# Two-layer decoder on eight cores: the stores of the second half's position scores, cut at row 16 in place of row 1

## The edit

The first piece of the second half's store has 16 rows in place of one, and the second piece starts at row 16 and has 112 rows in place of 127. The order of the issues, their waits and the bytes in all stay.

```diff
+        EDGE = 16
...
-                sp.dma_start(rows[HALF * u + u:HALF * u + HALF], padded[u:128, g, :, :].rearrange("p c j -> p (c j)")
+                first = EDGE if u else 0
+                sp.dma_start(rows[HALF * u + first:HALF * u + HALF], padded[first:128, g, :, :].rearrange("p c j -> p (c j)")
                              ).then_inc(S[f"x2_stored{u}{g}"], 16)
...
-            def first_row(g):
+            def first_rows(g):
...
-                sp.dma_start(rows[HALF:HALF + 1], padded[0:1, g, :, :].rearrange("p c j -> p (c j)")
+                sp.dma_start(rows[HALF:HALF + EDGE], padded[0:EDGE, g, :, :].rearrange("p c j -> p (c j)")
                              ).then_inc(S[f"x2_stored1{g}"], 16)
...
-            first_row(0)
-            first_row(1)
+            first_rows(0)
+            first_rows(1)
             load(0, 0)
-            first_row(2)
+            first_rows(2)
             load(0, 1)
-            first_row(3)
+            first_rows(3)
             load(0, 2)
             load(0, 3)
```

## The program it belongs to

```python
def rel_shift(x):
    b, h, q, k = x.shape
    x = jnp.pad(x, ((0, 0), (0, 0), (0, 0), (1, 0)))
    x = x.reshape(b, h, k + 1, q)[:, :, 1:, :].reshape(b, h, q, k)
    return x
q, k, v = proj(query, Wq, bq), proj(key, Wk, bk), proj(val, Wv, bv)
scores1 = jnp.einsum('bhqd,bhkd->bhqk', q + r_w_bias[None, :, None, :], k)
rel = (pos_enc[0, :kL] @ Wk + bk).reshape(kL, H, hd).transpose(1, 0, 2)
scores2 = rel_shift(jnp.einsum('bhqd,hkd->bhqk', q + r_r_bias[None, :, None, :], rel))
scores = (scores1 + scores2) / scale
scores = jnp.where(mask == 1, jnp.float32(-1000000000.0), scores)
attn = jax.nn.softmax(scores, axis=-1)
```

## The kernel as it stood

| what | value |
|---|---|
| time, median of 3 runs | 246.54 us (245.97 to 247.72) |
| the profiled execution's own time | 246.13 us |
| its span on the slowest core, core 7 | 244.3 us (other cores 238.4 to 243.8) |
| granted TensorE clock of core 7, mean | 0.677 |
| busy: TensorE, VectorE, ScalarE, GpSimd | 129.4, 116.2, 78.4, 53.9 us |
| share of the chain that ended last: SyncE's queue at L287; DMA of `rel` | 22%; 15% |

### Its profile

How to read it: one execution, slowest core, us unless ns; L and a number is a source line. 1 busy time by engine, 2 the same in 40 slices (tenths; PEclk the granted TensorE clock), 3 DMA queues, 4 the chain that set the end, 5 groups by cost and what they waited for, 6 DMA issues and landing times.

```text
span 244.3 us, 3074 instructions; the slowest of 8 cores (238.4 to 244.3 us)
## 1 busy us (share of the span) xinstructions
PE 129.4 (53%) x1077; PEld 77.8 (32%) x1077; DVE 116.2 (48%) x319; ACT 78.4 (32%) x165; POOL 53.9 (22%) x95
## 2 busy tenths in 40 slices
PE   6589688659997400000000008673737774797581
PEld 3355454324566200000000005452513533463240
DVE  1597789841677340000000006973576654806673
ACT  0667466671244200000000002364014332361831
POOL 5204532764003520000000000393300001000511
PEclk9979858755589755555555556997558755557979
DMA  7840004855000000000007411000000000000000
GB/s 152 138 158 3 0 3 174 177 170 176 26 25 28 26 25 26 26 25 26 25 26 147 142 44 75 3 3 0 0 0 0 4 0 0 0 4 0 3 0 21
DMA packets 4105, 11.47 MB, mean 47 GB/s; under 512 B 377, under 2 KB 1402, under 8 KB 4090
## 3 DMA queue, kind: packets, MB, share of 16 engines
q1 hardware_dynamic: 4090, 11.27, 16.8%
HBM read 6.93 MB, written 4.34 MB: 46 GB/s over the span
## 4 chain that ended last, share of the span: by engine, by line
SPq 22%; PE 20%; DMA 16%; DVE 12%; issue 6%; ACT 6%; POOL 5%; POOLq 0%; DVEq 0%; ACTq 0%
SPq L287 22%; DMA rel<-scores_x 15%; PE ps L584 3%; PE ps L496 3%; DVE max_parts L1332 2%; PE ps L566 2%; POOL w L456 2%; ACT padded L1096 1%; PE ps L662 1%; PE ps L616 1%; PE ps L624 1%; PE ps L666 1%; PE ps L489 1%; ACT padded L1033 1%; PE ps L524 1%
## 5 line engine op out<-in xcount | busy, mean ns | idle before, releaser
L1323 DVE CUSTOM_DVE_ANT_0 rel_sum<-rel,ps 128x256 f32<-128x256 f32 x32 | 17.9, 618 | 61.4 <-DMA rel<-scores_x 57.6
L553 PE MATMUL ps<-columns,rel 128*128 128x128 f32 x64 | 11.1, 325 | 64.0 <-DMA rel<-scores_x 62.9
L553 PEld LDWEIGHTS ps<-columns,rel 128*128 128x128 f32 x64 | 9.5, 214 | 64.8 <-DMA rel<-scores_x 63.2
L1009 ACT ACTIVATE probs<-ps 128x512 f32<-128x512 f32 x48 | 26.0, 595 | 11.5 <-PE ps L566 11.4
L1062 ACT ACTIVATE rel<-ps 128x128 f32<-128x128 f32 x2 | 0.6, 277 | 69.0 <-PE ps L658 69.0
L1332 DVE TENSOR_REDUCE max_parts<-ps 128x4 f16<-128x1024 f32 x16 | 19.2, 1226 | 3.8 <-PE ps L524 3.7
L371 POOL TENSOR_TENSOR rstd<-var_eps,mhalf 128x1 f32<-128x1 f32 x10 | 5.6, 557 | 65.9 <-DVE var_eps L1347 65.9
L584 PE MATMUL ps<-probs,v_aug 128*32 128x128 f32 x384 | 19.6, 348 | 0.8 <-ACT probs L1009 0.6
L449 POOL TENSOR_TENSOR fp_value<-fp_value,fp_magic 128x352 f32<-128x352 f32 x1 | 0.9, 942 | 70.0 <-DVE fp_magic L1394 70.0
L524 PE MATMUL ps<-k_stack,q_stack 64*128 64x256 f16 x96 | 11.3, 329 | 9.4 <-DVE q_stack L1271 3.5
L584 PEld LDWEIGHTS ps<-probs,v_aug 128*32 128x32 f32 x384 | 12.3, 135 | 4.8 <-ACT probs L1009 2.0
(11 more groups left out here) (241 smaller groups left out, 263.0 us busy)
## 6 DMA issues: line engine op xcount, KB each, us to landing
rel<-scores_x SPq DMA_DIRECT2D x8, 512.0 KB, 5.4
scores_x<-padded SPq DMA_DIRECT2D x4, 514.0 KB, 6.8
scores_x<-padded SPq DMA_DIRECT2D x4, 510.0 KB
w_ffn<-dram_w_ffn SPq DMA_DIRECT2D x1, 560.0 KB, 11.8
in_x<-dram_in_x SPq DMA_DIRECT2D x1, 512.0 KB, 6.4
w<-dram_w SPq DMA_DIRECT2D x1, 512.0 KB, 8.4
in_a<-dram_in_a SPq DMA_DIRECT2D x1, 325.5 KB, 3.4
in_y<-dram_in_y SPq DMA_DIRECT2D x1, 256.0 KB, 9.3
```

The lines of the kernel that those rows point to most:

```text
L553: pe.matmul(shifted_place(p, j, c), rel[:, u, g, HALF * c:HALF * c + HALF, j], ident, start=(j == 2 * p and c == 0), stop=False, is_transp ...
L1009: act.activation(probs[:, u, h:h + 2, :, :].rearrange("p h c t -> p (h c t)"), ps[:, SHIFT_BANK + p, :], ACT.Exp).then_inc(S["exp"], 1)
L1323: dve.tensor_tensor_reduce(rel_sum[:, j % 2, :], rel[:, u, g, :, j], ps[:, j // 2, (j % 2) * T:(j % 2) * T + T], 1.0, -3.0e38, ALU.add, AL ...
```

## Measured

Run time went down by 23.9%.

The changed kernel takes 189.22 us (median of 4 runs, 186.38 to 189.97) against 246.99 us (median of 4) for the kernel before. The ratio is 0.761, with a 95% interval of 0.753 to 0.769: 24% less time. Two of the four runs, 189.50 and 189.97 us, fell in a slower state that some executions of any kernel show, and the ratio leaves them out.

A forecast was written before the change was run, and what follows sets the result against it. It took SyncE's DMA queue, held by 127-row stores on one engine from about 57 to 146 us, as the bound. Removing 59.3 us of compute idle time from 246.5 gave 187.2; it predicted 187.5 us, range 182 to 194.

The forecast's parts named there:

- What bounds the kernel: From about 57 to 146 us, SyncE's DMA queue, held by four 127-row stores on one of 16 engines at 25 GB/s.
- Duration of a store: Second half's stores, split in 16 and 112 rows: each should take 2.6 to 3 us instead of 20.5, at 176 GB/s.
- What is gained is the idle time and not the store time: Between VectorE's last work at 88.56 us and the transpose ending at 148.32, now about 89.0: 59.3 us saved, not 82.
- Everything behind moves as a block: All work after the transpose that waited for the load moves up together, so 246.5 less 59.3 gives 187.2 us.
- The clock: Behind the removed pause the granted clock may differ; 4 to 6 us allowed either way.
- The way it could have been slower: Second half's stores: pieces short of 128 partitions use one engine, 82 us in all, loads held up, 249 us; slower 0.02.
- The sum: Whole kernel: 246.5 less 59.3 is 187.2 us; 187.5 us predicted, range 182 to 194.

## Review

### Why the prediction was right

The main cause, shown: the stores of 127 rows ran on one of the 16 DMA engines, and each of 112 rows runs on all of them. With one row less in the first piece (15 and 113 rows) the kernel took 239.72 us against 247.61 us before; with the 127 rows kept behind a single row, but cut in 112 and 15, it took 188.75 us; with 126 rows 188.38 us; with 123 rows, which 3 divides, 196.06 us and a DMA share of 0.19 to 0.21. The number of engines follows the divisors of the row count: the count of packets under 512 bytes, 377 before, rises by exactly what one for each engine of each piece asks for, in all five kernels (497 with 16 and 112 rows, 433 with 15 and 113, 433 with 2 and 126, 401 with 5 and 123, 497 with 1, 112 and 15). The Trainium skill, "DMA: Bandwidth & Descriptors", section "Why a DMA increments its semaphore by 16 and not by 1", states this rule: for a DMA issued as here, the largest number up to 16 that divides the slowest dimension of both sides, with 127 partitions as an example of one engine. The traces agree at 127, 113 and 123 rows (shares 0.06, 0.06 and 0.19), and at 126 rows, where the count of small packets is that of 14 engines (16 would give 441).

Point by point:

- What bounds the kernel. The prediction took the pause of about 57 to 146 us for one DMA engine's work, from 25 GB/s at a share of 0.06. Right: with 16 engines the share is 0.92 to 1.10 from 62 to 80 us, and the pause is gone. It misread one row on the way: it gave 11.3 us to the issue of the first of the four stores, where the trace has 0.32 us for the first and 11.3, 20.5 and 20.5 us for the next three. No term of its sum uses this.
- Duration of a store. It gave 2.6 to 3 us for one store, and about 80 us for the first awaited load, 90 us for the last, from 176 GB/s. That was not the rate at which stores run: it is the mean of a stretch in which the engines were busy for 0.51 of the time. In the changed kernel they moved 220 GB/s on average from 56 to 80 us, and nearly all was done at 80 us; one store of 112 rows took 13.1 us from issue to landing (median), as stores and loads share the engines. The step was mis-sized to the safe side, and this cost nothing, since the compute engines no longer wait for a load.
- What is gained is the idle time and not the store time. The four stores on one engine were 82 us; the prediction took only what lay between VectorE's last work and the transpose that needs it, and said 59.3 us. The transpose ended at 148.32 us before and ends at 89.68 us now, 58.6 us sooner. VectorE's last work ended 0.6 us later than before (89.14 against 88.56). The cause of this was not isolated. One difference ahead of it: eight projection matmuls at about 42.5 us took 2.05 us in place of 1.13, and the granted clock from 44 to 56.7 us was 0.50 against 0.56. With 126 rows, and with 112 and 15, the same work ended at 90.72 and 89.63 us.
- Everything behind moves as a block. The time from the end of that transpose to the end of the span was 96.0 us before and 94.9 us after; in the variants of 113, 126, 123 and 112 plus 15 rows it was 97.5, 95.4, 95.1 and 95.4 us. The span fell by 59.7 us: 58.6 from the gap and 1.1 from this tail.
- The clock. The prediction left 4 to 6 us for it either way. The granted clock of the tail was 0.71 before and 0.72 after, and TensorE's busy time in it 62.5 and 60.2 us. Behind the pause the kernel before had the higher clock at first, 0.86 against 0.79 in the first 24 us and 0.64 against 0.57 in the next 24, and then the lower one, 0.51 against 0.56 and 0.84 against 0.95, so that little was left over the whole.
- The way it could have been slower. The rival was one engine for any piece that isn't the whole tile, 249 us. The changed kernel itself excludes it, and the kernel with 112 rows from partition 1, at 188.75 us, excludes the starting partition too.
- The sum. 246.5 less 59.3 is 187.2, and 187.5 us was predicted; 189.22 us was measured, and the ratio 0.761 times 246.99 is 188.0. Both lie in the range of 182 to 194. The idle time that was taken away carries the number; the allowance for the clock was hardly used.

The same stretch in the kernel before and after (length, busy us and count of TensorE, its weight loads, VectorE, ScalarE and GpSimd, granted clock, DMA share, GB/s). Before:

```profile
56.00:80.00 24.00, 22.06 (x185) 14.20 (x184) 14.24 (x46) 8.64 (x20) 4.66 (x6) 0.72 0.17 61
```

After:

```profile
56.00:80.00 24.00, 22.18 (x185) 13.82 (x184) 14.14 (x45) 8.29 (x19) 4.88 (x7) 0.72 0.97 220
```

TensorE, VectorE and ScalarE do about the same work in the same time in both; what differs much is the last two columns. The full DMA engines take nothing from compute here.

### What to carry to other kernels

When a DMA moves at 25 GB/s and the DMA share sits at a sixteenth, look at the row count of the transfer ahead of anything else: peel off rows so that each piece's count is a multiple of 16, as a piece of one row leaves 127 (one engine here), and a piece of 16 leaves 112 (all). 126 rows on 14 engines were as good here (188.38 us, in one run). Value such a repair by the idle time of the compute engines between the last thing they could do and the first thing that waited, 59 us here, and not by the transfers' own 82 us. How slow a transfer may be before it costs depends on what follows in the same queue: three engines were not enough here, by about 8 us, because the load that was waited for stood behind the stores. Take as its deadline the first instruction that reads it: here eight transposes of 2 us stood before the point where the engines wait anyway. And look at every core: four of the eight moved 75 to 76 GB/s on three engines, the other four 61 to 69, and those set the time.

### What the runs showed of the hardware

- A DMA engine that stores alone moved 25 to 26 GB/s, on all eight cores. Three engines that store together moved 75 to 76 GB/s on cores 0, 1, 4 and 5 and 61 to 69 GB/s on cores 2, 3, 6 and 7 (123 rows, 68 to 74 us). While loads ran beside them, the three engines of core 6 fell from 21 to 23 GB/s each to 17 to 18. All sixteen together moved 220 GB/s over 24 us, 14 GB/s each, so that three engines, at 61 to 76 GB/s, were worth more than 3/16 of that, 41 GB/s.
- The count of packets under 512 bytes tells how many engines the transfers of a kernel used: it rose by one for each engine of each transfer in all five changed kernels.
- A backlog on one DMA engine holds the issuing queue: with 127 rows the first of four stores was issued in 0.32 us and the next three in 11.3, 20.5 and 20.5 us, and with 113 rows the next three took 6.8, 12.1 and 25.0 us. The loads behind them on that queue were not issued meanwhile, though the DMA share was 0.06 and the other 15 engines idle.
